# A feed-forward stage moved from a block of its own into the attention block, with its first two batches interleaved with the last attention unit, and the order of the first unit changed

**Profiler page.** The page is one execution under the profiler, slowest core; times in us unless marked ns, Lnnn a source line. Parts: engine busy times, 40 slices in busy tenths (PEclk is TensorE's granted clock), DMA queues, the critical chain, the costliest instruction groups (busy, mean ns, idle before and its releaser), DMA issues. The chain is left out here.

```text
span 1272.8 us, 32555 instructions
## 1 busy us (share of the span) xinstructions
PE 1235.2 (97%) x7142; PEld 1063.6 (84%) x7142; DVE 862.1 (68%) x2201; ACT 680.6 (53%) x1888; POOL 724.7 (57%) x811
## 2 busy tenths in 40 slices
PE   6996999999999999999999999999999999999797
PEld 3775888888888888888888888888888888888586
DVE  4564766777777666777676667767776677777365
ACT  3233655555566555555666555555665555556221
POOL 2344666666666666666666666666666666666100
PEclk8997999999999999999999999999999999999899
DMA  8953344333344443343433433333334433432111
GB/s 270 310 188 118 102 113 109 91 108 104 111 112 107 110 113 100 95 111 104 112 111 105 113 105 93 110 104 111 112 107 110 113 98 97 109 106 69 61 40 42
DMA packets 216634, 143.30 MB, mean 113 GB/s; under 512 B 163859, under 2 KB 177052, under 8 KB 216612
## 3 DMA queue, kind: packets, MB, share of 16 engines
q1 hardware_dynamic: 191332, 77.31, 24.4%
q10 hardware_dynamic: 20160, 48.96, 10.9%
q0 software_dynamic: 5120, 16.78, 4.7%
HBM read 134.43 MB, written 8.53 MB: 112 GB/s over the span
## 5 line engine op out<-in xcount | busy, mean ns | idle before, releaser
L930 ACT ACTIVATE P<-P,nb,rstd 128x640 f32<-128x640 f32 x256 | 235.3, 920 | 331.0 <-DVE nb L1026 324.7
L1020 DVE CUSTOM_DVE_ANT_0 P<-bank,mask 128x640 f32<-128x640 f32 x256 | 211.2, 825 | 124.4 <-PE bank L815 117.1
L910 ACT ACTIVATE pT_hi<-bank 128x512 fp32r<-128x512 f32 x320 | 179.6, 613 | 104.0 <-PE bank L834 103.9
L1002 DVE TENSOR_TENSOR pT_lo<-bank,pT_hi 128x512 fp32r<-128x512 f32 x320 | 201.8, 677 | 1.6 <-ACT pT_hi L910 1.6
L834 PEld LDWEIGHTS bank<-ident,P 128*128 128x128 f32 x1280 | 147.1, 141 | 38.8 <-ACT P L930 21.5
L834 PE MATMUL bank<-ident,P 128*128 128x128 f32 x1280 | 175.0, 276 | 3.3 <-ACT P L930 3.3
L1121 POOL TENSOR_TENSOR oT_lo<-oT,oT_hi 128x512 fp32r<-128x512 f32 x64 | 82.4, 1288 | 137.6 <-ACT oT_hi L914 137.6
L841 PE MATMUL b_o<-pT_hi,v_hi 128*128 128x512 f32 x320 | 138.8, 434 | 4.5 <-DVE pT_lo L1002 4.5
L793 PE MATMUL b_q<-wg_hi,xT 128*128 (+1 forms) x512 | 138.3, 392 | 0.0
L841 PE MATMUL b_o<-pT_lo,v_hi 128*128 128x512 f32 x320 | 126.7, 396 | 0.0
L841 PE MATMUL b_o<-pT_hi,v_lo 128*128 128x512 f32 x320 | 126.2, 394 | 0.0
(11 more groups left out here) (202 smaller groups left out, 2655.2 us busy)
## 6 DMA issues: line engine op xcount, KB each, us to landing
xT<-x1T_dram ACTq DMA_DIRECT2D x62, 512.0 KB, 4.3
wg_raw<-in_wg SPq DMA_DIRECT2D x71, 320.0 KB, 4.3
raw<-in_kT SPq DMA_DIRECT2D x1024, 16.0 KB
bc<-rden_dram SPq DMA_DIRECT2D x64, 256.0 KB, 3.1
mask<-mask_dram ACTq DMA_DIRECT2D x62, 160.0 KB, 4.4
adapter<-in_loraT SPq DMA_DIRECT2D x5, 1024.0 KB, 6.5
x1T_dram<-base_raw ACTq DMA_DIRECT2D x8, 512.0 KB, 3.1
adapter<-in_xT SPq DMA_DIRECT2D x8, 256.0 KB, 7.3
```

The source lines that it names most:

```text
L910: A.activation(pT_hi[:, k % NPT], bank[(k % 4) // 2][:, 512 * (k % 2):512 * (k % 2) + 512], ACT.Copy).then_inc(s_pth, 1)
L930: A.activation(P[:, h], P[:, h], ACT.Exp, bias=nb[:, h:h + 1], scale=rstd[:, par, h:h + 1], accum_out=den[:, h:h + 1]).then_inc(s_ex, 1)
L1002: V.tensor_tensor(pT_lo[:, k % NPT], bank[(k % 4) // 2][:, 512 * (k % 2):512 * (k % 2) + 512], pT_hi[:, k % NPT].bitcast(F32), ALU.subtrac ...
L1020: V.tensor_tensor_reduce(out=halves(P[:, h]), in0=bank[h % 2][:, :].rearrange("p (t n) -> p t n", t=2)[:, :, 0:NKEY // 2], in1=halves(mask ...
```

**Starting point.**

- time, median of 3 (range): 1274.66 us (1273.7 to 1275.09)
- the profiled execution: time, span: 1274.62 us, 1272.8 us
- PE busy: 1235.2 us, 97%
- DVE, ACT, POOL busy: 862.1, 680.6, 724.7 us
- PE busy in 95 to 120 us, where layer 0's end and unit 0 lie: 2.57 + 3.34 + 3.47 + 5.00 + 0.87 of five stretches of 5 us
- PE busy in 1140 to 1180 us: 39.59 of 40 us, granted clock 1.00
- PE busy in 1180 to 1190, 1190 to 1200, 1200 to 1210 us: 6.96, 6.81, 6.92 of 10 us each, granted clock 0.83, 0.87, 0.79
- PE busy in 1210 to 1260 us (feed-forward batches): 48.87 of 50 us, granted clock 1.00

**Reference program.**

```python
def layer0_ffn(x, y):          # y = x @ weight[adapter_ids].T; base product plus top-2 of 8 low-rank experts
    return y @ base_w.T + base_b + 2 * lora(y)

x1 = x + layer0_ffn(x, y)

# attention: q 32 heads, k/v 8 heads of 128; 512 cached keys from pages plus 128 own; RMS norm and rope
scores = where(valid, q @ k_all.T * SCALE, -1e30)
attn = softmax(scores) @ v_all @ Wo.T

def layer1_ffn(y):             # y = attn
    q = y @ Wq_w.T                                   # 16 router dimensions
    scores = q @ keys.T                              # 64 experts
    top_vals, top_idx = top_k(scores, 16)
    gate = sum(one_hot(top_idx, 64) * softmax(top_vals)[..., None])
    z = (y @ A_w.T).reshape(..., 64, 8) * gate[..., None]
    return z.reshape(..., 512) @ B_w.T * 2

out = x1 + layer1_ffn(attn)
```

**Change tried.** The layer-1 feed-forward is no longer a block of its own. Its code becomes functions that the attention block's engines call. Its SBUF tiles are laid over tiles of attention that are no longer used (rope, raw, base_raw, junk, xT, parts of the weight tiles), its PSUM tiles over attention's banks, and the router's query and scores share a bank with z. The copies of y by GpSimd go away, since y is read at fixed places; the loops are written out. keysT and x1 are loaded before the last unit. On PE, turn and inside of batch 0 and batch 1, and batch 0's router, stand between the parts of unit 63. On DVE the low part of y of batch 0 stands before out_norm of unit 62, and batch 0's gates stand before out_norm of unit 63. In unit 0 the next unit's key projection goes before low_out, x1_turn moves behind the first two turns of P, ACT's work on the turned x1 goes between its copies of P, PE waits for that work before the first product with V, and the wait for landed stores goes to the unit's end.

```diff
...
@@ -521,15 +521,11 @@
         schedule(step)
         x1T_hi(B - 2)
 
-        def last_x1():
-            store_x1(B - 1)
+        def last_x1T():
             x1T_hi(B - 1)
-
-        def last_store():
             store_x1T(B - 1)
-            act.wait_ge(s_stT, 16 * B)
-
-        return (lambda: store_x1T(B - 2)), (lambda: low_parts(B - 1)), last_x1, last_store
+
+        return (lambda: store_x1T(B - 2)), (lambda: low_parts(B - 1)), (lambda: store_x1(B - 1)), last_x1T
 
     def tensor(pe, project_kv, project_q):
         PE = nc.tensor
@@ -600,7 +596,7 @@
         adapter(0)
         pe.wait_ge(s_ident, 16)
         schedule(step)
-        return (lambda: low_turn(B - 1)), (lambda: low_out(B - 1, 1)), (lambda: x1_turn(B - 1))
+        return (lambda: low_turn(B - 1)), (lambda: low_out(B - 1, 1)), (lambda: x1_turn(B - 1)), (lambda: pe.wait_ge(s_xtlo, B))
 
...
+def layer1_ffn(nc, ctx, t, dram, keep, out, junk, bank, b_kv, b_q, b_y, b_o, s_ya, s_klo, s_vs):
...
+    def parts(at, n):
+
+        return [w[:, at:at + KT * n].rearrange("p (k n) -> p k n", k=KT) for w in (keep["wg_hi"], keep["wg_lo"])]
+
+    a_w, b_w = parts(0, NZ + RD), parts(KT * (NZ + RD), D)
+    keysT = sb("keysT", [RD, NE])
+    xT = keep["xT"]
+    yT = [xT[:, :, i] for i in range(2)]
+    rq = sb("rq", [128, RD])
+    rqT = sb("rqT", [RD, 128])
+    sc = keep["wg_raw"][:, 1, 6 * NE:7 * NE]
+    v1 = sb("v1", [128, 8])
+    v2 = sb("v2", [128, 8])
+    r1 = keep["wg_raw"][:, 1, 0 * NE:1 * NE]
+    r2 = keep["wg_raw"][:, 1, 1 * NE:2 * NE]
+    nm = sb("nm", [128, 1])
+    e = keep["wg_raw"][:, 1, 2 * NE:3 * NE]
+    sel = keep["wg_raw"][:, 1, 3 * NE:4 * NE]
+    es = keep["wg_raw"][:, 1, 4 * NE:5 * NE]
+    tot = sb("tot", [128, 1])
+    rt = sb("rt", [128, 1])
+    gate = keep["wg_raw"][:, 1, 5 * NE:6 * NE]
+    zg = junk[:, :, :].rearrange("p h n -> p (h n)")[:, 0:NZ]
+    zT = parts((B - 1) * CH, 128)
+    assert (B - 1) * CH + KT * 128 <= WCOLS
+    x1 = keep["rope"][:, :, :, :, :].rearrange("p b a c d -> p b (a c d)")
+    res = [(keep["base_raw"] if b < KT else keep["raw"])[:, b % KT] for b in range(B)]
...
+    def turned(a):
+        return a.rearrange("p (k n) -> p k n", k=KT)
+
+    p_y = [turned(b_y[:, :])] + [turned(bank[1][:, 0:512])] * (B - 1)
+    p_z = [[b_kv[:, :], b_q[:, :]], [bank[0][:, 0:512], bank[0][:, 512:1024]]]
+    p_qT = [p_z[slot][0][0:RD, 256:384] for slot in range(2)]
+    p_s = [p_z[slot][0][:, 384:384 + NE] for slot in range(2)]
+    p_zT = turned(bank[1][:, 512:1024])
+    p_o = b_o[:, :]
+
+    s_tick_sp, s_tick_dve, s_tick_pool = sem("f_tick_sp"), sem("f_tick_dve"), sem("f_tick_pool")
+    s_in = sem("f_in")
+    s_x1 = sem("f_x1")
+    s_yT = sem("f_yT")
+    s_yhi, s_ylo = sem("f_yhi"), sem("f_ylo")
...
+    GS = 10
+    HZ = NZ // 2
+    PASSES = ((0, 0), (0, 1), (1, 0))
+
+    def sync(sp):
+
+        def loads():
+            sp.dma_start(keysT[:, :], t["keysT"]).then_inc(s_in, 16)
+            sp.wait_ge(keep["s_st"], 16 * B)
+            sp.dma_start(x1, dram["x1"].rearrange("b p n -> p b n")).then_inc(s_x1, 16)
+
+        def stores():
+            for n in range(B):
+                sp.wait_ge(s_res, n + 1)
+                sp.dma_start(out[n:n + 1].rearrange("o p n -> (o p) n"), res[n]).then_inc(s_out, 16)
+            sp.wait_ge(s_out, 16 * B)
+
+        return loads, stores
+
+    def tensor(pe):
+        PE = nc.tensor
+
+        def turn_y(n):
+
+            pe.wait_ge(s_ya, (HK - 1) * B + n + 2)
+            for k in range(KT):
+                mm = PE.transpose(p_y[n][:, k], yacc[:, n, 128 * k:128 * k + 128], ident[:, :])
+            mm.then_inc(s_yT, 1)
+
+        def inside(n):
+            slot = n % 2
+            if n == 0:
+                pe.wait_ge(keep["s_ws"], UNITS + B - 1)
+            pe.wait_ge(s_ylo, n + 1)
+            terms = [(i, j, k) for i, j in PASSES for k in range(KT)]
+            for m, (i, j, k) in enumerate(terms):
+                for half, width in enumerate((HZ, HZ + RD)):
+                    mm = PE.matmul(p_z[slot][half][:, 0:width], yT[i][:, slot, k], a_w[j][:, k, HZ * half:HZ * half + width],
+                                   start=(m == 0), stop=(m == len(terms) - 1))
+            mm.then_inc(s_z, 1)
...
+        def rest():
+            for n in range(1, B):
+                if n > 1:
+                    inside(n)
+                if n < B - 1:
+                    turn_y(n + 1)
+                if n > 1:
+                    result(n - 2)
+                turn_q(n)
+                turn_z(n - 1)
+                key_scores(n)
+            result(B - 2)
+            turn_z(B - 1)
+            result(B - 1)
+
+        return turn_y, inside, turn_q, key_scores, rest
...
+        def z_hi(n):
+            act.wait_ge(s_zT, n + 1)
+            A.activation(zT[0], p_zT, ACT.Copy).then_inc(s_zhi, 1)
+
+        def q_copy(n):
+            act.wait_ge(s_z, n + 1)
+            A.activation(rq[:, :], p_z[n % 2][1][:, HZ:HZ + RD], ACT.Copy).then_inc(s_qs, 1)
+
+        def qT_copy(n):
+            if n > 0:
+                act.wait_ge(s_g, GS * n - GS + 1)
+            act.wait_ge(s_qT, n + 1)
+            A.activation(rqT[:, :], p_qT[n % 2], ACT.Copy).then_inc(s_qTs, 1)
+
+        def exponential(n):
+            act.wait_ge(s_g, GS * n + 3)
+            A.activation(e[:, :], sc[:, :], ACT.Exp, bias=nm[:, 0:1]).then_inc(s_e, 1)
+
+        def rest():
+            for n in range(1, B):
+                q_copy(n)
+                if n < B - 1:
+                    y_hi(n + 1)
+                qT_copy(n)
+                z_hi(n - 1)
+                exponential(n)
+            z_hi(B - 1)
+
...
+        def y_lo(n):
+            dve.wait_ge(s_yhi, n + 1)
+            V.tensor_tensor(yT[1][:, n % 2], p_y[n], yT[0][:, n % 2].bitcast(F32), ALU.subtract).then_inc(s_ylo, 1)
+
+        def z_lo(n):
+            dve.wait_ge(s_zhi, n + 1)
+            V.tensor_tensor(zT[1], p_zT, zT[0].bitcast(F32), ALU.subtract).then_inc(s_zlo, 1)
+
+        def gated(n):
+            slot = n % 2
+
+            wait_alone(dve, s_tick_dve, (s_g, GS * n + 1))
+
+            V.max(v1[:, :], sc[:, :]).then_inc(s_g, 1)
+            wait_alone(dve, s_tick_dve, (s_g, GS * n + 2))
...
+            V.tensor_scalar(gate[:, :], es[:, :], rt[:, 0:1], 2.0, ALU.mult, ALU.mult).then_inc(s_g, 1)
+            dve.wait_ge(s_g, GS * n + 10)
+            dve.wait_ge(s_z, n + 1)
+            for half in range(2):
+                experts = slice(NE // 2 * half, NE // 2 * (half + 1))
+                V.tensor_tensor(zg[:, HZ * half:HZ * half + HZ].rearrange("p (e r) -> p e r", r=RANK),
+                                p_z[slot][half][:, 0:HZ].rearrange("p (e r) -> p e r", r=RANK),
+                                gate[:, experts].unsqueeze(2).to_broadcast([128, NE // 2, RANK]), ALU.mult).then_inc(s_zg, 1)
+
+        def add_x1(n):
+            dve.wait_ge(s_x1, 16)
+            dve.wait_ge(s_o, n + 1)
+            V.tensor_tensor(res[n], p_o, x1[:, n], ALU.add).then_inc(s_res, 1)
+
+        def copy_scores(n):
+            dve.wait_ge(s_s, n + 1)
+            V.tensor_copy(sc[:, :], p_s[n % 2]).then_inc(s_g, 1)
+
+        def rest():
+            for n in range(1, B):
+                if n < B - 1:
+                    y_lo(n + 1)
+                if n > 1:
+                    add_x1(n - 2)
+                copy_scores(n)
+                z_lo(n - 1)
+                gated(n)
+            add_x1(B - 2)
+            z_lo(B - 1)
+            add_x1(B - 1)
+
+        return y_lo, copy_scores, gated, rest
+
+    return sync, tensor, scalar, vector
+
...
 
@@ -760,7 +1012,12 @@
                 unit(2 * i + 2, 0, "body")
             unit(LAST - 2, 1, "body", weights=False)
             unit(LAST - 1, 0, "body", more=False, weights=False)
+            f_loads, f_stores = last_sync(sp)
+            sp.wait_ge(s_rq, 3 * UNITS)
+            sp.wait_ge(s_rk, 3 * UNITS)
+            f_loads()
             unit(LAST, 1, "last", more=False, weights=False)
+            f_stores()
 
         @block.tensor
         def _(pe):
@@ -847,13 +1104,11 @@
                 pe.wait_ge(s_klo, u + 1)
                 pe.wait_ge(s_qkl, 2 * u + 2)
                 scores(u, (0, 1))
+                if n != "last":
+                    project_kv(u + 1, 1 - par)
                 if rest:
                     rest[1]()
-                if n != "last":
-                    project_kv(u + 1, 1 - par)
                 scores(u, (2, 3))
-                if rest:
-                    rest[2]()
                 if n != "last":
                     project_q(u + 1, 1 - par)
                 pe.wait_ge(s_ex, 4 * u + 4)
@@ -861,9 +1116,13 @@
                 p_turn(u, 1)
                 if n != "first":
                     output(u - 1)
+                if rest:
+                    rest[2]()
                 p_turn(u, 2)
                 p_turn(u, 3)
                 pe.wait_ge(s_vs, u + 1)
+                if rest:
+                    rest[3]()
```

(224 more changed lines are left out.)

161 lines of the change are left out of this document (removed).

**Effect.** The edit saved 0.92% of the run time.

The changed kernel took 1264.09 us (median of 4, 1262.56 to 1264.83); the kernel before, timed beside it, 1274.88 us. The ratio is 0.9908 with a 95% interval of 0.9885 to 0.9932. The profiled execution took 1263.83 us, with a span of 1261.7 us.

The account below looks back on a forecast made before the run. TensorE, 97% busy, was taken to bound the kernel. 1274.7 less 2.2 (unit 0) and 7.6 (unit 63 to batch 2) gave 1264.9 us; 1265.0 was expected, between 1261.5 and 1268.5 eight times in ten.

Parts of the forecast that it names:

- the two places where TensorE was idle: Unit 0, and the stretch from unit 63 to the first feed-forward batches; forecast gains 2.2 us and 7.6 us.
- its 7.6 us: Last unit: the product inside batch 2 was to begin near 1208.2 instead of 1215.84 us, a gain of 7.6 us.
- Unit 0's order: Unit 0: first product with V at 118.2 us instead of 120.41, a gain of 2.2 us.
- The step named for it: Unit 0: ScalarE's wait for the last stores goes; TensorE waits for the turned x1's low part instead; gain 2.2 us.
- The delay that the change causes in the last unit: Unit 63: turns of P delayed by 2.3 us; its normalisation, behind batch 0's gates, moved from 1193.35 to about 1198.5.
- The term that came out off its size: Unit 63: the last output product takes 4.6 us at a lowered clock and ends near 1206.2 us.
- The rest: From the product inside batch 2 on: both kernels run the same TensorE-bound batches and the same tail.

**Why the prediction was right, and which of its sizes were off.**

The forecast was 1265.0 us, in a range of 1261.5 to 1268.5, and the kernel took 1264.09 us, down from 1274.88. It was made by following each engine's order of instructions through the two places where TensorE was idle. Both places gave about what was forecast. In the last unit they did so mostly by the steps that were named, in unit 0 only in part.

**The main cause** is that the first two feed-forward batches run on TensorE while attention's last unit leaves it idle. With everything in one block but batches 0 and 1 begun only after unit 63's output product, the kernel took 1268.29 us, so the interleaving alone gives 4.2 us. Two idle times of 3.26 and 3.19 us stood in the last unit in that run. In the changed kernel the first is cut to 0.80 us and 1.3 us of waiting elsewhere, and the clock stays full through it: the output product of unit 62 takes 3.0 us (1182.32 to 1185.36), where it took 4.4 (1184.07 to 1188.49) before. The second is still there, 3.46 us long, behind the product inside batch 1.

**The single block** gives about another 2.7 us in front of batch 2, and perhaps the 0.65 us behind it. The first product inside batch 0 began 1.2 us sooner, since TensorE no longer waited 1.06 us at the barrier. It took 3.0 instead of 4.5 us, because the clock did not fall a second time as it had behind the waits of 1.06 and 1.50 us. This is read from the traces of the two kernels; the barrier was not taken out alone. The forecast had both inside its 7.6 us and did not name them apart.

**Unit 0's order** was forecast to give 2.2 us, by the earlier first product with V. With the old order put back alone, the kernel took 1266.95 us, so it gives 2.9 us; the traces before and after give 2.65. That product began at 118.26 us, forecast 118.2, before 120.41. Such a close hit is luck in part, since 0.35 us of the difference lie ahead of unit 0, where nothing changed. The step named for it was that ScalarE's wait for its last stores goes and TensorE waits for the low part of the turned x1 in its place. Both happened, but the exchange shows no gain: TensorE's wait was 4.54 us and is 4.65, and from the second half of the scores to the product with V it was 11.42 us and is 11.52. The 1.8 us that unit 0 gains up to that product lie ahead of the second half of the scores, which begins 1.9 us sooner. There the key projection of unit 1 now fills a wait of 1.53 us that stood before the product of layer 0's low part; the rest lies in the matmuls around it. An estimate from the rows before says that this move alone would do: the product with V began 9.66 us behind the turn of x1, and that turn, kept behind the second half of the scores, would start near 108.5, which gives 118.2 as well. No run here tries the two apart. What the forecast also left out is the clock behind the wait: from that product to unit 1 it took 6.96 us before and 6.11 after, since the clock was full again after about 3.3 us and not 5.2. That adds 0.85 us.

**The delay that the change causes in the last unit** was sized well. The turns of P came 2.0 us later in the unit (forecast 2.3). The normalisation of unit 63, behind batch 0's gates, came 22.7 us after the unit's start (forecast 22.9, before 17.7). Swapping the two in VectorE's queue brought the kernel to 1258.26 us. So the change as made gives away 5.8 us of what it could gain.

**The term that came out off its size** is the last output product. It was put at 4.6 us, as it took before; in the profiled execution of the changed kernel it took 5.46 us, all at the low clock. That is why the stretch of this execution gained 6.9 and not 7.6 us. It took 4.4 us in the run with unit 0's old order, where the order around it is the same, and there the stretch was 1.2 us shorter. So the 4.6 us lie inside what one order shows from one execution to another. That the length is the clock's was shown by filling the 3.46 us of idle time with 14 products that nobody reads: the output product then took 3.0 us, the granted clock of the ten microseconds around it was 1.00 and not 0.74, and the kernel took 1261.79 us. So idle time costs twice here: 3.46 us of waiting, and about 2.4 us of slow work behind it. The Trainium skill, in "TensorE: Matmul & The Clock Gate", section "What's actually happening", describes the clock as gated by TensorE's own activity between 1.2 and 2.4 GHz; the traces agree, with matmuls of 512 columns spaced 0.43 us behind the idle time and 0.23 us in the run that filled it.

**The rest was said to be unchanged**, and it was 0.65 us shorter, in all five kernels that have the feed-forward in attention's block (56.25 to 56.33 us, before 56.96). 0.2 us of it lies behind the last addition; the remainder may come from the loops that are written out, which was not tried alone. The units between, where nothing changed, took 1047.6 to 1048.4 us in six traces; the 0.6 us by which the changed kernel was shorter there is inside that spread, and so is the difference of the start.

So the total is a sum of misses of both signs. The profiled spans differ by 11.1 us where 9.8 were forecast: unit 0 gave 0.45 us more, the last stretch 0.7 less, the rest 0.65 more, and 0.94 us lie in stretches that vary by as much between executions of the same work. That the time came within 1 us of the forecast is in part luck.

**What to carry to other kernels.**

Where a saturated stage ends in a chain of dependent steps and another saturated stage follows, begin the second stage's first independent batches in the first's gaps (4.2 us here); the Trainium skill, in "Perfetto Trace Analysis", section "Optimization Strategy", states that kernels with several regimes may gain from interleaving them, and these 4.2 us agree. In each in-order queue, put the work moved in behind the step that the old chain waits for: one swap of a normalisation and a batch of gates was worth 5.8 us. Look for idle time ahead of the wait that catches the eye: here a wait of 1.53 us that was filled moved everything behind it, while the long wait stayed as long as it was. When you size an idle time on TensorE, add the slow work behind it. Take it from rows at the low clock and give it as a range: the same 12 matmuls behind the same 3.46 us took 4.4 us once and 5.46 us once.

**What the runs showed of the hardware.**

An idle time of 3.2 to 3.5 us on TensorE was followed by about 3 to 5.5 us of matmuls at half speed in all the traces that had one, and the same instructions after the same gap needed 4.4 us in one execution and 5.46 us in another. In the longer case the granted clock had fallen to 0.50 at about 1196.8 us, over a microsecond before TensorE resumed at 1197.91 us, and was back at 1.00 at about 1203.6 us. Single waits of 1.3, 0.8 and 1.5 us in the last unit and behind it left the granted clock at 1.00. Two waits of 1.06 and 1.50 us, with 0.63 us of turns between them, were followed by a clock of 0.50 for about 3.4 us in the kernel before. Adding 3.36 us of useless matmuls to fill a gap of 3.46 us made the kernel 2.3 us faster.
